# Affine of the first layer norm on two engines, query splits inside the first selection, ranks copied ahead of a split, two last additions on GpSimd

**Profiler page.** One profiled execution on the slowest core, in us unless ns is written; L12 is line 12 of the kernel. 1 busy time (PEld: TensorE's weight loads), 2 busy tenths in 40 slices (PEclk: granted clock), 3 DMA queues, 4 the chain that ended last, 5 costly groups with the idle time before them and its releaser, 6 DMA issues. The chain is left out here.

```text
span 1826.3 us, 40055 instructions
## 1 busy us (share of the span) xinstructions
PE 1770.0 (97%) x13200; PEld 1087.4 (60%) x13200; DVE 1381.5 (76%) x2986; ACT 993.9 (54%) x2012; POOL 366.5 (20%) x610
## 2 busy tenths in 40 slices
PE   7997999999999999999999999999999999999998
PEld 3444555555565555646645444888888887884443
DVE  5788887868778787788857454777777777777986
ACT  5545766246671576618844334666666666663332
POOL 0000000000000000001100771332323233224660
PEclk9998999999999999999999999999999999999999
DMA  9941433133331333326628885788888888867983
GB/s 366 396 155 29 105 59 70 46 81 71 60 57 50 85 59 69 72 75 116 110 82 191 299 279 180 267 295 300 292 293 287 301 291 294 297 214 258 306 273 129
DMA packets 277259, 331.34 MB, mean 181 GB/s; under 512 B 194216, under 2 KB 195752, under 8 KB 270000
## 3 DMA queue, kind: packets, MB, share of 16 engines
q1 hardware_dynamic: 253104, 189.66, 36.8%
q0 software_dynamic: 24064, 140.52, 21.6%
HBM read 216.87 MB, written 67.13 MB: 155 GB/s over the span
## 5 line engine op out<-in xcount | busy, mean ns | idle before, releaser
L475 POOL TENSOR_SCALAR erec<-erec 128x1 f32<-128x1 f32 x256 | 48.7, 190 | 857.3 <-DVE erec L922 855.9
L1866 DVE SCALAR_TENSOR_TENSOR wp<-raw,wp 128x2816 f16<-128x2816 f32 (+1 forms) x90 | 199.7, 2219 | 19.8 <-ACT wp L1669 19.8
L645 ACT ACTIVATE probs<-probs,nmx 128x512 f32<-128x512 f32 (+3 forms) x256 | 141.0, 551 | 81.2 <-DVE nmx L938 81.2
L2136 PE MATMUL fb<-tiles,wp 128*128 128x256 f16 (+1 forms) x1728 | 169.6, 255 | 0.0
L1669 ACT ACTIVATE wp<-raw 128x2816 f16<-128x2816 f32 (+1 forms) x90 | 165.5, 1839 | 3.4 <-DMA raw<-in_w13s 3.2
L2152 PE MATMUL fb<-wp,rhp 128*128 128x512 f16 (+3 forms) x864 | 163.9, 343 | 0.0
L2136 PEld LDWEIGHTS fb<-tiles,wp 128*128 128x128 f16 x1728 | 144.7, 98 | 16.0
L1871 DVE SCALAR_TENSOR_TENSOR wp<-raw,wp 128x1536 f16<-128x1536 f32 (+1 forms) x92 | 114.5, 1245 | 48.6 <-ACT wp L1674 48.4
L1726 ACT ACTIVATE rhp<-rhf 128x256 f16<-128x256 f32 (+1 forms) x144 | 54.8, 381 | 174.9 <-DVE rhf L1942 174.9
L857 DVE SCALAR_TENSOR_TENSOR small<-rl,iw,small 128x128 f32<-128x128 f32 x240 | 124.6, 545 | 14.7 <-ACT rl L588 14.7
L1041 PE MATMUL pair<-kiT,qiT 128*128 128x128 f16 (+3 forms) x624 | 108.2, 300 | 19.3 <-DVE qiT L963 9.8
(11 more groups left out here) (318 smaller groups left out, 3580.7 us busy)
## 6 DMA issues: line engine op xcount, KB each, us to landing
raw<-in_w13s SPq DMA_DIRECT2D x42, 512.0 KB, 5.4
sorted_scratch<-zrow SPq DMA_DIRECT2D x20, 1024.0 KB, 13.3
tiles<-sorted_scratch SPq DMA_DIRECT2D x32, 512.0 KB, 4.8
expert_scratch<-later SPq DMA_DIRECT2D x32, 512.0 KB, 3.7
raw<-in_w2s SPq DMA_DIRECT2D x44, 256.0 KB, 3.3
xt<-in_x SPq DMA_DIRECT2D x20, 256.0 KB, 4.1
oT<-in_wqi SPq DMA_DIRECT2D x4, 1024.0 KB, 7.8
wo<-in_wmod SPq DMA_DIRECT2D x4, 1024.0 KB, 10.6
```

What stands on the lines that cost most here:

```text
L645: act.activation(probs[:, span(t)], probs[:, span(t)], ACT.Exp, scale=-1.0, bias=nmx[:, t:t + 1], accum_out=esum[:, t:t + 1]).then_inc(s[" ...
L1866: dve.scalar_tensor_tensor(out=wp13[:, slot, LO, 0:width], in0=raw13[:, slot, 0:width], scalar=SW, in1=wp13[:, slot, HI, 0:width], op0=ALU ...
L2136: ins = pe.matmul(HB[u][ct][0:m, g, 0:w], wp13[:, u, a, a0:a0 + m], xT[:, u, c * KT + k, 0:w], start=(n == 0), stop=(n == 11))
```

**Starting point.**

| | us |
|---|---|
| median of 3 runs | 1828.57 |
| lowest to highest | 1826.61 to 1832.46 |
| the profiled execution, its time | 1828.09 |
| the profiled execution, its span | 1826.3 |
| PE busy | 1770.0 (97%) |
| DVE busy | 1381.5 (76%) |
| ACT busy | 993.9 (54%) |
| POOL busy | 366.5 (20%) |

**Computes.**

```python
mod = (silu(c) @ wmod).reshape(4, 6, 1, 512)
sa, ca, ga, sb, cb, gb = (mod[:, i] for i in range(6))      # ga, gb kept away from 0
h = layernorm(x) * (1 + ca) + sa
qi = hadamard(h @ wq_idx); ki = hadamard(h @ wk_idx); iw = h @ w_iw
I = einsum('bth,bhts->bts', iw, relu(einsum('bthd,bsd->bhts', qi, ki)))
vals, idx = top_k(where(causal, I, NEG), 64)
q, k, v = h @ wq, h @ wk, h @ wv                              # 16 heads of q, one of k and v
x = x + ga * (softmax(q . k[idx] * 128**-0.5) @ v[idx] @ wo)
h = layernorm(x) * (1 + cb) + sb
shared = (silu_and_mul(h @ shared_gate_up.T) @ shared_down.T) * sigmoid(h @ sgate.T)
experts = sum over the 4 best experts e: p_e * silu_and_mul(h @ w13_e.T) @ w2_e.T
out = x + gb * (shared + experts)
```

**Modification.** Four edits. (1) In the first layer norm of the kernel ScalarE does the affine of channel blocks 0 and 1, VectorE that of blocks 2 and 3, into a second pair of buffers; the row of modulation 1 is copied after the two steps for the standard deviation and not before them. (2) The low parts of the first index query and the first attention query of phase 1 are written inside the selection of batch 0, ahead of rounds 6 and 7, together with the modulation columns. (3) The copy of the ranks goes ahead of the next weight split on ScalarE. (4) Of the last four output additions, tiles 0 and 1 go to GpSimd, tiles 2 and 3 stay on VectorE behind the four scalings.

```diff
+            def ln_affine_first():
+                act.wait_ge(s["mod_ok"], 1)
+                for k in range(2):
+                    act.wait_ge(s["lnT_mm"], k + 1)
+                    act.activation(rl[:, k, :], LNB[k][:], ACT.Identity, bias=modS[:, 0, k, 0:1],
+                                   scale=modS[:, 1, k, 0:1]).then_inc(s["ln_aff"], 1)
+                for k in range(KT):
+                    if k < 2:
+                        act.wait_ge(s["ln_aff"], k + 1)
+                        src = rl[:, k, :]
+                    else:
+                        act.wait_ge(s["ln_affv"], k - 1)
+                        act.sem_inc(s["ln_aff"])
+                        src = probs[:, (k - 2) * S:(k - 1) * S]
+                    act.activation(ln_part(0, HI, k), src, ACT.Copy).then_inc(s["ln_hi"], 1)
...
             take_row(0)
-            take_row(1)
             ln_sd(0, (0, 1))
             ln_sd(0, (2, 3))
+            take_row(1)
             split_hi(0)
-            ln_affine(0)
+            ln_affine_first()
...
+            def ln_first():
+                dve.wait_ge(s["mod_ok"], 1)
+                for k in (2, 3):
+                    dve.wait_ge(s["lnT_mm"], k + 1)
+                    dve.tensor_scalar(probs[:, (k - 2) * S:(k - 1) * S], LNB[k][:], modS[:, 1, k, 0:1], modS[:, 0, k, 0:1],
+                                      ALU.mult, ALU.add).then_inc(s["ln_affv"], 1)
+                split_lo(0)
+                for k in range(KT):
+                    dve.wait_ge(s["ln_hi"], k + 1)
+                    src = rl[:, k, :] if k < 2 else probs[:, (k - 2) * S:(k - 1) * S]
+                    dve.tensor_tensor(ln_part(0, LO, k), src, ln_part(0, HI, k), ALU.subtract).then_inc(s["ln_lo"], 1)
...
             modulation_columns(True)
-            split_lo(0)
-            ln_lo(0)
+            ln_first()
...
-            topk(0, lambda: kv_lo(1), 4)
-            modulation_columns(False)
+            def first_qi():
+                dve.wait_ge(s["qi_hi"], H + 1)
+                dve.scalar_tensor_tensor(out=qiT[:, LO, :], in0=PJ[0][:], scalar=SQ / (SX * SW), in1=qiT[:, HI, :],
+                                         op0=ALU.mult, op1=ALU.subtract).then_inc(s["qi_lo"], 1)
+            def first_q():
+                modulation_columns(False)
+                dve.wait_ge(s["q_hi"], 1)
+                dve.scalar_tensor_tensor(out=qT[:, LO, :], in0=PJ[1][:], scalar=SQ / (SX * SW), in1=qT[:, HI, :],
+                                         op0=ALU.mult, op1=ALU.subtract).then_inc(s["q_lo"], 1)
+            topk(0, {4: lambda: kv_lo(1), 6: first_qi, 7: first_q})
...
+            pool.wait_ge(s["fin_x"], TT)
+            for t in range(2):
+                pool.wait_ge(s["sh_ev"], NT - TT + t + 1)
+                pool.tensor_tensor(xt[:, t, :], xt[:, t, :], racc[:, NT - TT + t, :], ALU.add).then_inc(s["fin_p"], 1)
...
                 act.activation(hp[:, slot, HI, :], hf[:, slot, :], ACT.Copy).then_inc(s["h_hi"], 1)
+                if b == 0 and at(j, 0):
+                    take_ranks()
                 ahead(b, j, u)
...
             unit(0, 0, 0)
-            take_ranks()
...
                     dve.scalar_tensor_tensor(out=racc[:, n, :], in0=YB[t][:], scalar=sig[:, n:n + 1],
                                              in1=gbB[:, (B - 1) % 2, :], op0=ALU.mult, op1=ALU.mult).then_inc(s["sh_ev"], 1)
-                    if t > 0:
-                        add(t - 1)
-                add(TT - 1)
+                for t in range(2, TT):
+                    add(t)
```

More of the change, by code:

```diff
@@ L185, in attention_block @@
         names = """ident_ok causal_ok c_in sc_ok row_mm row_ok col_mm mod_ok g_ok g_st
-            w_hi w_lo xn_stat xn_ln xn_sd xn_ok lnT_mm ln_aff ln_hi ln_lo kv_mm kv_hi kv_lo iw_ok
+            w_hi w_lo ln_affv xn_stat xn_ln xn_sd xn_ok lnT_mm ln_aff ln_hi ln_lo kv_mm kv_hi kv_lo iw_ok
             qi_mm qi_hi qi_lo logit_mm relu_ok acc_ok q_mm q_hi q_lo score_mm sm_ok exp_ok rec_ok
@@ L790, in kv_lo, with topk @@
                                           ALU.mult).then_inc(s["iw_ok"], 1)
-            def topk(b, midway=None, MIDWAY=TOPK // 32):
+            def topk(b, midway):
                 dve.wait_ge(s["acc_ok"], 4 * H * (b + 1))
@@ L801, in topk @@
                 for r in range(TOPK // 8):
-                    if midway and r == MIDWAY:
-                        midway()
+                    if r in midway:
+                        midway[r]()
                     for t in range(TT):
@@ L961, in body @@
                     gi, gs = H * bi + h, H * bs + h
-                    dve.wait_ge(s["qi_hi"], gi + 1)
-                    dve.scalar_tensor_tensor(out=qiT[:, LO, :], in0=PJ[0][:], scalar=SQ / (SX * SW), in1=qiT[:, HI, :],
-                                             op0=ALU.mult, op1=ALU.subtract).then_inc(s["qi_lo"], 1)
+                    if bs > 0 or not at(h, 0):
+                        dve.wait_ge(s["qi_hi"], gi + 1)
+                        dve.scalar_tensor_tensor(out=qiT[:, LO, :], in0=PJ[0][:], scalar=SQ / (SX * SW), in1=qiT[:, HI, :],
+                                                 op0=ALU.mult, op1=ALU.subtract).then_inc(s["qi_lo"], 1)
                     if not at(h, 0):
@@ L969, in body @@
                     if at(h, 0, 1):
-                        q_lo(h)
+                        if bs > 0 or not at(h, 0):
+                            q_lo(h)
                         acc(h, bi, 0, at(h, 0))
@@ L1020, in _ @@
                 if do_idx:
-                    topk(bi, lambda g=g, o_lo=o_lo: o_lo(H - 1, g), 2)
+                    topk(bi, {2: lambda g=g, o_lo=o_lo: o_lo(H - 1, g)})
                 if ph + 1 < B:
@@ L1424, in ffn_block @@
             back_in rank_mm rank_ok pos_ok widx_ok racc_ok w13_hi w13_lo w2_hi w2_lo g_mm u_mm silu_ok h_ok h_hi h_lo dn_mm
-            sh_ev xT_mm xt_a xt_d hr_mm hr_silu hr_ok hr_hi hr_lo yr_mm yr_a yr_d dchain pcopy pseen comb fin_t fin_x fin_ok late_mm""".split()
+            sh_ev xT_mm xt_a xt_d hr_mm hr_silu hr_ok hr_hi hr_lo yr_mm yr_a yr_d dchain pcopy pseen comb fin_t fin_x fin_ok fin_p late_mm""".split()
         s = {n: sem("f_" + n) for n in names}
@@ L1571, in store_tile @@
             def store_tile(n):
-                sp.wait_ge(s["fin_ok"], n + 1)
+                if n < NT - TT:
+                    sp.wait_ge(s["fin_ok"], n + 1)
+                elif n < NT - 2:
+                    sp.wait_ge(s["fin_p"], n - (NT - TT) + 1)
+                else:
+                    sp.wait_ge(s["fin_ok"], n - 1)
                 sp.dma_start(out_d[n // TT, tok(n % TT), :], xt[:, n % TT, :]).then_inc(out_st[n % TT], 16)
```

**After the run.** About level: a run takes 0.2% less time than it did.

The changed kernel takes 1825.08 us (median of 17 runs, 1822.97 to 1827.20) against 1828.05 us (17 runs, 1826.49 to 1832.46): ratio 0.998, 95% interval [0.9972, 0.9987]. That is 2.4 to 5.1 us, where 6.0 us were forecast. The profiled execution took 1824.8 us, span 1822.8 us, 3.5 us under the span before.

What follows compares the result with a forecast made beforehand. TensorE, busy 97% of the span, was taken as the bound, with wins only where it idles: 1.9 + 2.2 + 1.0 + 0.9 = 6.0 us (0.33%), giving 1822.6 us, 8 times in 10 between 1819 and 1826.5.

Steps and rivals of the forecast that it cites:

- within 0.3%: Whole kernel: the outcome of a time within 0.3% of the kernel before, chance 0.44; faster by over 0.3% had 0.51.
- First layer norm, forecast 1.9 us: First layer norm: four low parts follow one another on VectorE, ending near 23.1 us, so key and value products start 1.9 us earlier.
- its two sources: First layer norm: VectorE doing the second pair of affines, and the standard deviation moved up by about 1.5 us; together 1.9 us.
- Selection, forecast 2.2 us: Phase 1 selection: with both low parts written inside it, that head's logits and scores run under the last rounds; 2.2 us.
- the softmax starts 2.2 us earlier: Behind the selection's mask VectorE waits for two activations at most, so the first softmax starts near 154.6, not 156.80 us.
- Ranks, forecast 1.0 us: Ranks: TensorE's 1.6 us wait for their copy counted as 1.0 us, since the split behind moves back by the copy.
- Tail, forecast 0.9 us: Last output additions: without two of four, VectorE ends about 1.1 us earlier; stores go in order, so 0.9 us was counted.
- GpSimd's two should fit beside it: Tail: GpSimd's two additions should run beside VectorE's remaining two, as part of the 0.9 us term.
- The feared way to a slower kernel: Phase 1 re-phased by its earlier start, 16 heads losing 0.5 us each, plus slow GpSimd tail addition: 1833 us; slower: 0.05.

**Why the prediction had the direction right and the gain twice too large.**

The change made the kernel 3.0 us faster, in the medians, where 6.0 us were forecast; in the profiled execution it was 3.5 us. The time lies inside the forecast's range, but a gain of 0.16% is the outcome "within 0.3%", which had been given 0.44, and not the likelier one. The main cause of the gain is the first layer norm, with 2.6 us by the start of the selection; this is read from the traces, as no run undid that edit alone. What halved the forecast is the end of the program, which had to wait for GpSimd, and a gain in the selection that went to TensorE's clock.

**First layer norm, forecast 1.9 us: the size right, its two sources not.** The key and value products started at 22.96 us and not at 25.01 us, 2.05 us earlier, when VectorE had written four low parts in a row, as forecast. But 1.93 us of this was there when TensorE began to transpose the normalised rows, at 14.52 us and not at 16.45 us: the standard deviation no longer stands behind the row copy on ScalarE, which the forecast had put at 1.5 us. From the transposes to the first product it took 8.44 us in place of 8.56 us (8.43 to 8.45 us in all six traces with the edit), so VectorE's share in the affine seems to have brought 0.12 us; no run had one of the two without the other. By the start of the first selection the gain was 2.56 us. The added 0.5 us is TensorE's clock and was not forecast: the first products took 5.95 us in place of 6.51 us, with a granted clock of 1.00 from 27 to 29 us where it had been 0.50. It varies, too: these products took 5.31 to 6.19 us in the six traces, and the selection started 1.7 to 3.5 us earlier than before.

**Selection, forecast 2.2 us: the first half right, the step "the softmax starts 2.2 us earlier", booked as a gain of the kernel, failed.** The softmax did come 2.6 us nearer to the selection's start. But with the logits and scores of the first attention head of phase 1 (head 0) worked off under the selection, TensorE stood idle from 151.6 to 155.9 us, the granted clock fell to 0.50 in the middle of head 1, whose matmuls then took almost twice as long (2.42 us for 1.31 us), and at head 2 only 0.93 us were left. With 18 matmuls whose result nobody reads put into that gap and nothing else changed, the clock stayed at 1.00, head 2 came 2.63 us earlier still and the median was 1821.05 us. With the two low query parts written behind the selection again and nothing else changed, the low clock was back in head 0, and head 2 came 0.54 us later than in the changed kernel. The amount is not fixed: in one of four traces of kernels with the edit and without added matmuls the clock fell at other moments, once already in head 0, and 2.7 us were left.

**Ranks, forecast 1.0 us: right in mechanism, the term too large.** The wait for the copy went from 1.64 us to another of 1.10 us, for VectorE's low part, and putting the copy back behind the weight split, alone, cost 0.55 us. The trace of before also shows 1.7 us of low clock behind this wait; with the edit undone the wait of 1.65 us came back, but the clock was low 15 us ahead of it and not behind it. Whether the edit has to do with the clock stays open.

**Tail, forecast 0.9 us: wrong in sign.** The failed step is "GpSimd's two should fit beside it". They fitted only in part: counted from the start of the last down product the last addition ended at 5.48 us in place of 6.06 us, 0.58 us earlier where the forecast had 1.1 us, as one of VectorE's two took 1.31 us beside GpSimd's and not 0.68 us. SyncE was through with the stores at 8.0 us in place of 8.4 us, so that less than 0.5 us could have been won, and not 0.9 us. What the forecast left out, and what turned the sign, is the end of GpSimd's program: its closing drain lasted 5.65 us past its last instruction, to 1822.6 us, while SyncE was ready at 1820.6 us, and the program closed behind it at 1822.8 us. From the last down product to the end it took 10.19 us in place of 8.64 us, a loss of 1.55 us. With the additions back on VectorE the stretch was 8.64 us again and the kernel took 1823.4 us; with the additions on VectorE and one memset of 0.10 us left late on GpSimd it was 10.90 us.

So the terms as measured are 2.6 + 0.9 + 0.55 - 1.55 = 2.5 us, against 1.9 + 2.2 + 1.0 + 0.9 = 6.0 us. The other 1.0 us of the span's 3.5 us belongs to no forecast term: the 1.7 us of low clock behind the ranks and 0.27 us in the mixture are missing from the trace of the changed kernel, and 0.95 us ahead of the rank products came on top. The feared way to a slower kernel, 16 heads that lose 0.5 us each and a GpSimd addition of over 3 us, did not occur: the stretch from head 2 of phase 1 to the rank products took 809.35 us before and 810.30 us after, and one GpSimd addition took 1.27 us.

**What to carry to other kernels.**

Before an engine is given work at the very end, look up when its own closing drain ended and how far behind its last instruction: work there is free only if that lag still ends before the last store. When an edit fills an idle gap of TensorE by pulling work forward, look for the new gap behind that work and at the granted clock after it, and count the gain at the first instruction behind the next steady stretch, not at the one that was moved. Where an edit has two parts on one chain, compare the times at an instruction between them: here 1.93 us of the gain stood ahead of the part that the second engine took over, and only 0.12 us behind it. And a low clock seen once, in one profile, is not yet a property of the place: see whether it returns in another trace before an edit is credited with it.

**What the runs showed of the hardware.**

GpSimd's closing drain ended 5.65 us behind its last addition and 5.7 us behind a memset of 0.10 us; in the kernel before, 6.7 us behind its last indirect DMA, but there 35 us ahead of the end.

VectorE was held up by GpSimd's addition. Of the changed kernel's two last additions on VectorE one took 1.31 us and the other 0.68 us, as the view of that line has them (shortest, median, longest, in ns):

```profile
L2034 DVE TENSOR_TENSOR early<-early,racc x2: 679/994/1308, 1816.2 to 1817.4; 128x512 f32<-128x512 f32 x2
```

The slow one began at 1816.18 us, while GpSimd's second addition ran until 1816.95 us; with all four on VectorE each took 0.68 us. The Trainium skill, "SBUF — State Buffer", section "SBUF: two separate sides", says that VectorE and GpSimd share one pair of ports, that a VectorE operation with two SBUF inputs and a GpSimd one that reads SBUF exclude each other for the whole instruction, and that the later one blocks; the trace agrees roughly: the slow addition ended at 1817.49 us, 0.54 us behind the end of GpSimd's, where such an addition alone takes 0.68 us.

TensorE's clock had two levels in these rows, 1.00 and 0.50 of 2.4 GHz. In the selection it fell inside the 9.76 us for which the engine waited in the kernel before, and behind a wait of 4.29 us in the changed kernel; eighteen matmuls in the gap of 4.29 us kept it up. The Trainium skill, "TensorE: Matmul & The Clock Gate", section "What's actually happening", describes the low level as the default, which activity lifts; the run with the filled gap agrees (1.00 in place of 0.50 through head 1). Idle time is not needed for a fall: with the rank copy put back the clock fell about the end of 132 matmuls of 128x17 that took 3.51 us, in a stretch with TensorE busy for 4.99 of 5 us; in the other six traces it stayed at 1.00 through the same matmuls.
